# The last stage of a five-stage kernel on one core: chunk 0's matmuls interleaved with the soft gate, its spread weights in banks 4 and 5

## The chip, the core and the metric

The kernel runs on one core of a Trainium2 chip. TensorE (PE in the profile) multiplies matrices and writes to PSUM, eight banks of 128 partitions by 512 float32; PEld is its loading of weights. VectorE (DVE), ScalarE (ACT) and GpSimd (POOL) work on tiles; SyncE (SP) issues DMAs. The engines run side by side, each takes its own instructions in order, and semaphores tie them together. The metric is the device time of one execution in microseconds (us).

## The reference, cut to what matters

The reference sends a 16x16x16x64 float32 image through a self-attention over the batch, a convolutional focal block, a windowed attention, a mixture of 16 experts, a full attention per image and, last, a soft mixture of 8 small networks. Only the last part is touched:

```python
feat = jnp.mean(x, axis=0)
w = jax.nn.softmax(feat @ Wr + br, axis=-1)          # soft gate: (256 positions, 8 experts)
h = relu(_bn(einsum('bfd,edh->bfeh', x, W1) + b1))   # first layer
h = relu(_bn(einsum('bfeh,ehk->bfek', h, W2) + b2))  # second layer
y = einsum('bfeh,ehd->bfed', h, Wo) + bo             # third layer
return einsum('bfed,fe->bfd', y, w)
```

The gate depends on the position alone, not on the image, so its weights are worked out once per execution. Every expert takes part with its weight.

## The kernel before, in words

Each engine has one hand-written program. The order of the lines in an engine's block is the order of its work; nothing is rescheduled, and every dependency is a semaphore that is counted up by one instruction and awaited by another.

The last stage splits the 4096 tokens into 8 chunks of 512 and the 8 experts into 4 pairs; a pair fills the 128 partitions, so there are 32 items n = 4 * chunk + pair. For each item:

- `first` (L731 to L733): two matmuls (high and low part of the first layer's weights) into bank 0 or 1. ACT applies normalisation and relu from there into `relu1` (L1088).
- `second` (L751 to L755): one matmul in float32 (two hardware passes) into bank 2 or 3. ACT puts its normalised relu into bank 7 for even pairs and bank 6 for odd ones (L1075).
- DVE multiplies that by the spread gate weights `wsp` into `relw` (L1560) and rounds it to `relwh` (L1563). POOL takes the difference of the two into `relwl` (L1692).
- `third` (L765 to L771): two matmuls, of `relwh` and of `relwl`, which add up over the four pairs of a chunk in bank 4 or 5.

Per chunk, ACT then copies the sum to `mixC` (L1080), PE turns it back in four transposes (`fold_mix`, L774 to L778), DVE adds it to the tokens in two additions (L1549, L1551), and SP stores the result. In PE's program `third` of an item stands four items behind its `first`, so the items of chunk 0 reach their third layer within chunk 1.

Before chunk 0 stands the soft gate, once. PE multiplies the averaged features (L729), DVE and ACT make the softmax, PE transposes the weights into bank 4 (L742), DVE copies them to `wT8` (L1534). Then `weights_out` spreads them: four float32 matmuls of 256 columns (L748), one for each pair, into banks 4, 6, 4, 6. DVE copies each result to `wsp` (L1537). Two further matmuls make the weighted output bias in bank 5 (L763), which DVE adds to the tokens in four additions between chunk 0's items (L1543).

Bank 6 is also where ACT puts the second layer of odd pairs, so before the change ACT's item 1 waits until all four copies to `wsp` are done (L1071 to L1072), and PE waits for the third copy before it goes on to chunk 0's remaining matmuls (`pe.wait_ge(S("wsp_sb"), 3)`, L801).

Of the kernel before, what the change touches and what calls it, by code (L numbers as in the profile page):

```python
# [20 lines left out]
ALU = mybir.AluOpType  # L21
AX = mybir.AxisListType

B, H, W, C = 16, 16, 16, 64
P = 128
# [3 lines left out]
BH = B * H  # L29
NBP = 2 * B  # L30
BANK = 512
# [8 lines left out]
E2, NPAIR = 8, 4  # L40
# [8 lines left out]
            sel2=NPAIR * P, w2=NPAIR * P, Wo=NPAIR * C, bo=C) | {k: NPAIR for k in BN}  # L49
# [91 lines left out]
def build(nc, d, out):  # L141

    ctx = ExitStack()
    with ctx:
        sems = {}

        def S(name):
            if name not in sems:
                sems[name] = ctx.enter_context(nc.semaphore(name))
            return sems[name]  # L150
# [30 lines left out]
        PS = [ctx.enter_context(nc.psum_tensor(f"ps{i}", [P, BANK], F32)) for i in range(8)]  # L181

        early, middle, late = (sb(n, [P, sum(c.values())]) for n, c in (("early", EARLY), ("middle", MIDDLE), ("late", LATE)))
        K = {}
# [42 lines left out]
        yS = sb("yS", [P, TOK], F32R)  # L227
# [25 lines left out]
        wsp = at("wsp", [P, NPAIR, 2 * P], BASE + 7 * BIG)  # L253
        wT8 = at("wT8", [E2, 2 * P], BASE + 7 * BIG + 4096)
# [120 lines left out]
        def _(pe):  # L375
            mm, tr = pe.matmul, pe.transpose

            pe.wait_ge(S("ld_early"), 16)
            for k in range(NK):
                pe.wait_ge(S(f"ld_x{k // 2}"), 16)  # L380
                for j in range(4):
                    ins = tr(cols(PS[k], j, P), cols(xR, 4 * k + j, P), ident)
# [7 lines left out]
            for pp in range(16):  # L390
                ins = mm(PS[0][:, 0:P], cols(gS, pp, P), cols(fS, pp, P), start=(pp == 0), stop=(pp == 15))
# [339 lines left out]
            def first(q, y_i):  # L731
                mm(PS[q % 2][:, :], V1h[:, q], y_i, start=True, stop=False)
                mm(PS[q % 2][:, :], V1l[:, q], y_i, start=False, stop=True).then_inc(S("l1_ps"), 1)  # L733
# [7 lines left out]
            for r in range(2):  # L741
                ins = tr(PS[4][0:E2, r * P:(r + 1) * P], lg2[:, r * E2:(r + 1) * E2], ident)  # L742
            ins.then_inc(S("expert_ps"), 1)
            pe.wait_ge(S("expert_sb"), 4)
            def weights_out(q):
                if q >= 2:
                    pe.wait_ge(S("wsp_sb"), q - 1)
                mm(PS[4 + q % 2 * 2][:, 0:BH], K["sel2"][0:E2, q * P:(q + 1) * P], wT8[:, :],  # L748
                   start=True, stop=True).then_inc(S("wsp_ps"), 1)

            def second(n, q):  # L751
                pe.wait_ge(S("relu1_sb"), n + 1)
                if not (isinstance(n, int) and n < 2):
                    pe.wait_ge(S("relu2_ps"), n - 1)
                mm(PS[2 + q % 2][:, :], cols(K["w2"], q, P), relu1[q][:, :], start=True, stop=True).then_inc(S("l2_ps"), 1)  # L755

            weights_out(0)
            weights_out(1)
            second(0, 0)
            weights_out(2)  # L760
            weights_out(3)
            for r in range(2):
                ins = mm(PS[5][:, r * C:(r + 1) * C], wT8[:, r * P:(r + 1) * P], K["bo"][0:E2, :], start=True, stop=True)  # L763
            ins.then_inc(S("wsp_ps"), 1)

            def third(bank, n, q):
# [10 lines left out]
                    ins = tr(cols(PS[bank], j, P), cols(mixC, j, P), ident)  # L777
                ins.then_inc(S("mix_fold"), 1)  # L778

            def tail(i, odd, begun=False, added=None):  # L780

                y_i = yS[:, bass.ds(i * BANK, BANK)]
                for q in range(NPAIR):
                    n = NPAIR * i + q
                    if not (begun and q < 2):
                        first(q, y_i)
                        second(n - 1, (q - 1) % NPAIR)
                    if begun:  # L790
                        continue
                    if q == 0:
                        if added is not None:
                            pe.wait_ge(S("out_ready"), added)
                        elif isinstance(i, int) and i == 2:
                            pe.wait_ge(S("bo_added"), NK)
                    third(5 - odd, n - NPAIR, q)
                    if q == 2 and not (isinstance(i, int) and i == 1):
                        fold_mix(4 + odd, i - 1)

            pe.wait_ge(S("wsp_sb"), 3)  # L801
            tail(0, 0, begun=True)
            tail(1, 1)
            tail(2, 0)
            tail(3, 1, added=1)
# [13 lines left out]
        def _(act):  # L819
# [248 lines left out]

            def second(n, q):
                act.wait_ge(S("l2_ps"), n + 1)  # L1070
                if isinstance(n, int) and n == 1:  # L1071
                    act.wait_ge(S("wsp_sb"), 4)  # L1072
                elif not (isinstance(n, int) and n == 0):
                    act.wait_ge(S("relw_sb"), n - 1)
                act.activation(PS[7 - q % 2][:, :], PS[2 + q % 2][:, :], ACT.Relu, bias=sh2[:, q:q + 1], scale=sc2[:, q:q + 1])\  # L1075
                    .then_inc(S("relu2_ps"), 1)
# [30 lines left out]
        def _(dve):  # L1107
# [3 lines left out]
            def over(x, shape, axis):  # L1111
                return x.unsqueeze(axis).to_broadcast(shape)
# [421 lines left out]
            dve.tensor_copy(wT8[:, :], PS[4][0:E2, 0:2 * P]).then_inc(S("expert_sb"), 1)  # L1534
            for q in range(NPAIR):
                dve.wait_ge(S("wsp_ps"), q + 1)
                dve.tensor_copy(wsp[:, q, :], PS[4 + q % 2 * 2][:, 0:BH]).then_inc(S("wsp_sb"), 1)  # L1537

            def add_output_bias(k):
                if k == 0:  # L1540
                    dve.wait_ge(S("wsp_ps"), NPAIR + 1)
                tk = cols(t, k).rearrange("p (b x) -> p b x", b=4)
                TT(tk, tk, over(PS[5][:, 0:P], [P, 4, P], 1), ALU.add).then_inc(S("bo_added"), 1)  # L1543

            def add_mix(bank, i, chunks):
                dve.wait_ge(S("mix_fold"), chunks)
# [165 lines left out]
```

## Time and profile before

| what | value |
|---|---|
| median of 3 runs | 517.18 us (515.06 to 520.08) |
| the profiled execution's own time | 517.06 us |
| its span, first to last instruction | 515.2 us |
| mean granted TensorE clock over the span | 0.922 |
| PE busy (share of the span) | 458.6 us (89%) |
| DVE | 358.6 us (70%) |
| ACT | 304.9 us (59%) |
| POOL | 294.1 us (57%) |

The times are those of one program on one core; the span leaves 1.86 us of the execution's own time outside. A busy share is an average over stages with different limits. The last stage, from the gate's features to the last addition, takes up the span from about 442.7 to 513.0 us. A matmul's duration in the profile reaches from its start to a modelled end, with the pipeline's latency in it; matmuls that follow each other overlap, so what one costs is read from the distance between starts.

### The profile page before, as it was taken

The numbers are of one execution on the slowest core, as the hardware profiler recorded it, in microseconds if no ns is written. First come the engines' busy times: TensorE is split into PE (matmuls) and PEld (weight loads), VectorE is DVE, ScalarE is ACT, GpSimd is POOL, SyncE is SP. The second block draws the span as 40 slices with busy tenths as digits, with TensorE's granted clock in tenths as the row PEclk, the third lists the DMA queues.
The fourth block names the chain that finished last, engine by engine and source line by source line (L and its number), as shares of the span: only waits on it lengthen the run. The fifth ranks groups of instructions, "written<-read, shape, count | busy, mean of one in ns | idle before, by whom it ended". The sixth has DMA issues, their size and how long they took to land.

```text
span 515.2 us, 7402 instructions
## 1 busy us (share of the span) xinstructions
PE 458.6 (89%) x2151; PEld 358.0 (69%) x2151; DVE 358.6 (70%) x652; ACT 304.9 (59%) x564; POOL 294.1 (57%) x224
## 2 busy tenths in 40 slices
PE   5786999897696989999999999999878994999995
PEld 3564599775375858888887888877667884766663
DVE  1243203866757888898989898988866669487665
ACT  2102314131254377877787787878677773698883
POOL 1202459830505038988989898898965005076664
PEclk9787999999576579999999999999998996999999
DMA  6995420021000067534544454442000000000001
GB/s 235 434 297 80 81 42 0 11 73 22 0 0 1 1 260 269 226 165 180 215 177 164 173 223 174 163 163 84 0 2 2 1 1 0 1 0 20 13 20 31
DMA packets 18672, 51.59 MB, mean 100 GB/s; under 512 B 4433, under 2 KB 13265, under 8 KB 14161
## 3 DMA queue, kind: packets, MB, share of 16 engines
q1 hardware_dynamic: 18352, 50.17, 28.5%
q10 hardware_dynamic: 288, 1.05, 0.6%
q8 instruction: 15, 0.25, 0.2%
q14 instruction: 17, 0.13, 0.1%
HBM read 47.28 MB, written 1.31 MB: 94 GB/s over the span
## 4 chain that ended last, share of the span: by engine, by line
issue 32%; POOL 28%; PE 24%; DVE 11%; ACT 3%; DMA 1%; POOLq 1%; DVEq 0%; ACTq 0%
POOL hidl L1638 13%; POOL relwl L1692 6%; DVE hid L1414 2%; PE ps L684 2%; PE ps L538 2%; PE ps L452 2%; POOL sumV L1606 2%; POOL small L1622 1%; POOL prodV L1604 1%; PE ps L675 1%; POOL x1P L1594 1%; PE ps L550 1%; PE ps L400 1%; PE ps L504 1%; PE ps L527 1%
## 5 line engine op out<-in xcount | busy, mean ns | idle before, releaser
L1638 POOL TENSOR_TENSOR hidl<-hid,hidh 128x512 fp32r<-128x512 f32 x126 | 162.7, 1296 | 39.3 <-ACT hidh L968 31.4
L968 ACT ACTIVATE hidh<-hid 128x512 fp32r<-128x512 f32 x126 | 79.6, 632 | 39.2 <-DVE hid L1414 38.4
L1407 DVE TENSOR_TENSOR prod<-dsp,ps 128x512 f32<-128x512 f32 x128 | 88.0, 688 | 19.7 <-PE ps L568 7.6
L1414 DVE TENSOR_TENSOR hid<-prod,ps 128x512 f32<-128x512 f32 x128 | 87.0, 681 | 0.0
L947 ACT ACTIVATE ps<-ps 128x512 f32<-128x512 f32 x128 | 74.2, 581 | 0.0
L1622 POOL TENSOR_TENSOR small<-small 128x8 f32<-128x8 f32 x16 | 28.9, 1815 | 75.8 <-DVE small L1235 75.8
L1692 POOL TENSOR_TENSOR relwl<-relw,relwh 128x512 fp32r<-128x512 f32 x32 | 41.0, 1282 | 31.1 <-DVE relwh L1563 31.1
L563 PE MATMUL ps<-yS,W1h 128*128 128x512 f32 (+1 forms) x128 | 52.4, 410 | 1.9 <-ACT ps L947 1.9
L567 PE MATMUL ps<-yS,W2h 128*128 128x512 f32 (+1 forms) x128 | 50.9, 397 | 0.0
L568 PE MATMUL ps<-yS,W2l 128*128 128x512 f32 (+1 forms) x128 | 50.8, 397 | 0.0
L592 PE MATMUL ps<-hidh,W3hl 128*128 128x512 f32 x124 | 49.2, 397 | 1.8 <-POOL hidl L1638 1.8
L564 PE MATMUL ps<-yS,W1l 128*128 128x512 f32 (+1 forms) x128 | 50.6, 395 | 0.0
L452 PE MATMUL ps<-X,band_w 128*128 128x240 f32 (+3 forms) x240 | 48.8, 363 | 1.1 <-DMA X<-ctxC 1.1
L592 PE MATMUL ps<-hidl,W3hl 128*128 128x512 f32 x124 | 48.6, 392 | 0.0
L452 PEld LDWEIGHTS ps<-X,band_w 128*128 128x128 f32 x240 | 44.8, 189 | 4.5 <-issue 2.0
L755 PE MATMUL ps<-relu,late 128*128 128x512 f32 x64 | 32.7, 592 | 0.0
L1560 DVE TENSOR_TENSOR relw<-ps,wsp 128x512 f32<-128x512 f32 x32 | 22.1, 691 | 13.3 <-ACT ps L1075 13.2
L563 PEld LDWEIGHTS ps<-yS,W1h 128*128 128x128 f32 x128 | 24.5, 191 | 9.5 <-ACT ps L947 3.3
L592 PEld LDWEIGHTS ps<-hidh,W3hl 128*128 128x128 f32 x124 | 23.2, 187 | 11.2 <-issue 3.5
L1088 ACT ACTIVATE relu<-ps,small 128x512 f32<-128x512 f32 x32 | 24.8, 778 | 7.5 <-PE ps L733 7.0
L567 PEld LDWEIGHTS ps<-yS,W2h 128*128 128x128 f32 x128 | 24.4, 190 | 5.6 <-DVE prod L1407 0.2
L568 PEld LDWEIGHTS ps<-yS,W2l 128*128 128x128 f32 x128 | 24.5, 191 | 5.4
(250 smaller groups left out, 893.6 us busy)
## 6 DMA issues: line engine op xcount, KB each, us to landing
dsp<-dsp_rows SPq DMA_DIRECT2D x31, 1024.0 KB, 4.7
band_w<-in_band SPq DMA_DIRECT2D x1, 3584.0 KB, 21.1
band_w<-in_band SPq DMA_DIRECT2D x1, 2560.0 KB, 13.0
band_w<-in_band SPq DMA_DIRECT2D x1, 1536.0 KB, 7.4
late<-in_late SPq DMA_DIRECT2D x1, 1242.0 KB, 24.8
xR<-in_x ACTq DMA_DIRECT2D x2, 512.0 KB, 5.6
w1raw<-in_L_ffn_w SPq DMA_DIRECT2D x2, 512.0 KB, 27.6
w2raw<-in_L_ffn_w SPq DMA_DIRECT2D x2, 512.0 KB, 12.2
```

The source lines that it names most:

```text
L452: ins = mm(dst[:, :, h0:h1], band_w[:, (DY0[s] + dy) * CG + cg, :], src[:, :, h0 + off:h1 + off], start=(dy == pad), stop=(dy == taps_y[-1]))
L563: mm(PS[e % 2][:, :], W1h[:, e], y_i, start=True, stop=False)
L564: mm(PS[e % 2][:, :], W1l[:, e], y_i, start=False, stop=True).then_inc(S("h1_ps"), 1)
L567: mm(PS[2 + e % 2][:, :], W2h[:, e], y_i, start=True, stop=False)
L568: mm(PS[2 + e % 2][:, :], W2l[:, e], y_i, start=False, stop=True).then_inc(S("h2_ps"), 1)
L592: ins = mm(PS[bank][:, :], W3hl[:, e].rearrange("p l c -> p (l c)"), part[e % 4][:, :], start=(e == 0 and part is hidh), stop=(e == NE - 1 ...
L947: act.activation(PS[4 + e % 2][:, :], PS[e % 2][:, :], ACT.Silu).then_inc(S("silu_sb"), 1)
L968: act.activation(hidh[e % 4][:, :], hid[e % 4][:, :], ACT.Copy).then_inc(S("hidh_sb"), 1)
L1407: TT(prod[e % 2][:, :], dsp[e // 4][:, e % 4, :], PS[2 + e % 2][:, :], ALU.mult).then_inc(S("prod_sb"), 1)
L1414: TT(hid[e % 4][:, :], prod[e % 2][:, :], PS[4 + e % 2][:, :], ALU.mult).then_inc(S("hid_sb"), 1)
L1638: TT(hidl[e % 4][:, :], hid[e % 4][:, :], hidh[e % 4][:, :].bitcast(F32), ALU.subtract).then_inc(S("hidl_sb"), 1)
L1692: TT(relwl[q][:, :], relw[q][:, :], relwh[q][:, :].bitcast(F32), ALU.subtract).then_inc(S("relwl_sb"), 1)
```

## The change

PE's program changes between the gate's transposes and chunk 1. Before, the four spreading matmuls, item 0's second layer and the bias matmuls came first, and the first layers of items 2 and 3 and the second layers of items 1 and 2 followed behind a wait for the third copy. Now these first and second layers stand between the spreading matmuls, the wait for `wT8` comes after item 0's second layer and item 2's first layer, and the bias matmuls come last. The spread weights go to banks 5, 4, 5, 4 in place of 4, 6, 4, 6, the bias to columns 256 to 383 of bank 5 in place of 0 to 127, and ACT's wait of item 1 for the copies is gone. No instruction on a tile is added or removed. DVE's program keeps its order: four copies to `wsp`, then item 0's multiplication.

```diff
--- before.py
+++ after.py
@@ -741,11 +741,10 @@
             for r in range(2):
                 ins = tr(PS[4][0:E2, r * P:(r + 1) * P], lg2[:, r * E2:(r + 1) * E2], ident)
             ins.then_inc(S("expert_ps"), 1)
-            pe.wait_ge(S("expert_sb"), 4)
             def weights_out(q):
                 if q >= 2:
                     pe.wait_ge(S("wsp_sb"), q - 1)
-                mm(PS[4 + q % 2 * 2][:, 0:BH], K["sel2"][0:E2, q * P:(q + 1) * P], wT8[:, :],
+                mm(PS[5 - q % 2][:, 0:BH], K["sel2"][0:E2, q * P:(q + 1) * P], wT8[:, :],
                    start=True, stop=True).then_inc(S("wsp_ps"), 1)
 
             def second(n, q):
@@ -754,13 +753,19 @@
                     pe.wait_ge(S("relu2_ps"), n - 1)
                 mm(PS[2 + q % 2][:, :], cols(K["w2"], q, P), relu1[q][:, :], start=True, stop=True).then_inc(S("l2_ps"), 1)
 
+            second(0, 0)
+            first(2, yS[:, 0:BANK])
+            pe.wait_ge(S("expert_sb"), 4)
             weights_out(0)
             weights_out(1)
-            second(0, 0)
+            second(1, 1)
+            first(3, yS[:, 0:BANK])
             weights_out(2)
             weights_out(3)
+            second(2, 2)
+            pe.wait_ge(S("wsp_sb"), 3)
             for r in range(2):
-                ins = mm(PS[5][:, r * C:(r + 1) * C], wT8[:, r * P:(r + 1) * P], K["bo"][0:E2, :], start=True, stop=True)
+                ins = mm(PS[5][:, BH + r * C:BH + (r + 1) * C], wT8[:, r * P:(r + 1) * P], K["bo"][0:E2, :], start=True, stop=True)
             ins.then_inc(S("wsp_ps"), 1)
 
             def third(bank, n, q):
@@ -777,18 +782,15 @@
                     ins = tr(cols(PS[bank], j, P), cols(mixC, j, P), ident)
                 ins.then_inc(S("mix_fold"), 1)
 
-            def tail(i, odd, begun=False, added=None):
+            def tail(i, odd, added=None):
 
 
 
                 y_i = yS[:, bass.ds(i * BANK, BANK)]
                 for q in range(NPAIR):
                     n = NPAIR * i + q
-                    if not (begun and q < 2):
-                        first(q, y_i)
-                        second(n - 1, (q - 1) % NPAIR)
-                    if begun:
-                        continue
+                    first(q, y_i)
+                    second(n - 1, (q - 1) % NPAIR)
                     if q == 0:
                         if added is not None:
                             pe.wait_ge(S("out_ready"), added)
@@ -798,8 +800,6 @@
                     if q == 2 and not (isinstance(i, int) and i == 1):
                         fold_mix(4 + odd, i - 1)
 
-            pe.wait_ge(S("wsp_sb"), 3)
-            tail(0, 0, begun=True)
             tail(1, 1)
             tail(2, 0)
             tail(3, 1, added=1)
@@ -1068,9 +1068,7 @@
 
             def second(n, q):
                 act.wait_ge(S("l2_ps"), n + 1)
-                if isinstance(n, int) and n == 1:
-                    act.wait_ge(S("wsp_sb"), 4)
-                elif not (isinstance(n, int) and n == 0):
+                if not (isinstance(n, int) and n < 2):
                     act.wait_ge(S("relw_sb"), n - 1)
                 act.activation(PS[7 - q % 2][:, :], PS[2 + q % 2][:, :], ACT.Relu, bias=sh2[:, q:q + 1], scale=sc2[:, q:q + 1])\
                     .then_inc(S("relu2_ps"), 1)
@@ -1534,13 +1532,13 @@
             dve.tensor_copy(wT8[:, :], PS[4][0:E2, 0:2 * P]).then_inc(S("expert_sb"), 1)
             for q in range(NPAIR):
                 dve.wait_ge(S("wsp_ps"), q + 1)
-                dve.tensor_copy(wsp[:, q, :], PS[4 + q % 2 * 2][:, 0:BH]).then_inc(S("wsp_sb"), 1)
+                dve.tensor_copy(wsp[:, q, :], PS[5 - q % 2][:, 0:BH]).then_inc(S("wsp_sb"), 1)
 
             def add_output_bias(k):
                 if k == 0:
                     dve.wait_ge(S("wsp_ps"), NPAIR + 1)
                 tk = cols(t, k).rearrange("p (b x) -> p b x", b=4)
-                TT(tk, tk, over(PS[5][:, 0:P], [P, 4, P], 1), ALU.add).then_inc(S("bo_added"), 1)
+                TT(tk, tk, over(PS[5][:, BH:BH + P], [P, 4, P], 1), ALU.add).then_inc(S("bo_added"), 1)
 
             def add_mix(bank, i, chunks):
                 dve.wait_ge(S("mix_fold"), chunks)
```

On PE, right behind the gate's transposes (L742), this stood in the program before, with L748 `weights_out`, L755 `second`, L763 the bias, L732 and L733 `first`; `ps0` to `ps7` are the PSUM banks, and brackets name the semaphores that an instruction waits for:

```order
L748 MATMUL ps4<-wT8_158,late_51 128x256 [waits expert_sb]
L748 MATMUL ps6<-wT8_158,late_51 128x256
L755 MATMUL ps2<-relu1_0_139,late_51 128x512 [waits relu1_sb]
L748 MATMUL ps4<-wT8_158,late_51 128x256 [waits wsp_sb]
L748 MATMUL ps6<-wT8_158,late_51 128x256 [waits wsp_sb]
L763 MATMUL ps5<-late_51,wT8_158 128x64 x2
L732 MATMUL ps0<-yS_97,V1h_137 128x512 [waits wsp_sb]
L733 MATMUL ps0<-yS_97,V1l_138 128x512
L755 MATMUL ps3<-relu1_1_140,late_51 128x512 [waits relu1_sb]
```

On the same engine from the same place this stands now (L747 is `weights_out`, L754 `second`, L768 the bias):

```order
L754 MATMUL ps2<-relu1_0_139,late_51 128x512 [waits relu1_sb]
L732 MATMUL ps0<-yS_97,V1h_137 128x512
L733 MATMUL ps0<-yS_97,V1l_138 128x512
L747 MATMUL ps5<-wT8_158,late_51 128x256 [waits expert_sb]
L747 MATMUL ps4<-wT8_158,late_51 128x256
L754 MATMUL ps3<-relu1_1_140,late_51 128x512 [waits relu1_sb]
L732 MATMUL ps1<-yS_97,V1h_137 128x512
L733 MATMUL ps1<-yS_97,V1l_138 128x512
L747 MATMUL ps5<-wT8_158,late_51 128x256 [waits wsp_sb]
L747 MATMUL ps4<-wT8_158,late_51 128x256 [waits wsp_sb]
L754 MATMUL ps2<-relu1_2_141,late_51 128x512 [waits relu2_ps,relu1_sb]
L768 MATMUL ps5<-late_51,wT8_158 128x64 [waits wsp_sb]
```

The first pair of spreading matmuls has moved behind one second and one first layer, the second pair behind two of each; from item 3's second layer on, both programs read alike.

On ACT only a wait goes. Its items 0 to 2 before, with L1088 the first layer's relu and L1075 the second's:

```order
L1088 ACTIVATE relu1_0_139<-ps0,small_52 128x512 [waits l1_ps,bn_ready]
L1088 ACTIVATE relu1_1_140<-ps1,small_52 128x512 [waits l1_ps]
L1075 ACTIVATE ps7<-ps2,small_52 128x512 [waits l2_ps]
L1088 ACTIVATE relu1_2_141<-ps0,small_52 128x512 [waits l1_ps]
L1075 ACTIVATE ps6<-ps3,small_52 128x512 [waits wsp_sb,l2_ps]
```

And now, in the same place:

```order
L1086 ACTIVATE relu1_0_139<-ps0,small_52 128x512 [waits l1_ps,bn_ready]
L1086 ACTIVATE relu1_1_140<-ps1,small_52 128x512 [waits l1_ps]
L1073 ACTIVATE ps7<-ps2,small_52 128x512 [waits l2_ps]
L1086 ACTIVATE relu1_2_141<-ps0,small_52 128x512 [waits l1_ps]
L1073 ACTIVATE ps6<-ps3,small_52 128x512 [waits l2_ps]
```

Item 1's second relu no longer waits for `wsp_sb`; its place is the same.

## Rows read from the trace of the kernel before

**Rows 1.** Busy time by engine in stretches of the span, with shares and clock.

```profile
core 0: us, PE busy (x) PEld busy (x) DVE busy (x) ACT busy (x) POOL busy (x), PEclk, DMA share, GB/s
446.00:448.00 2.00, 1.73 (x6) 0.96 (x6) 1.06 (x3) 0.62 (x1) 0.00 (x0) 1.00 0.00 0
...
456.00:458.00 2.00, 2.00 (x9) 1.29 (x8) 1.93 (x4) 1.74 (x3) 1.62 (x2) 1.00 0.00 0
...
470.00:480.00 10.00, 10.00 (x37) 6.39 (x36) 6.82 (x14) 8.60 (x14) 6.76 (x6) 1.00 0.05 16
```

**Rows 2.** Timeline of PE at the stage's start: start, duration, idle before and releaser.

```profile
445.38 0.38 PE L742 MATMUL ps<-early,small 128*8 128x128 f32 x2
446.27 1.13 PE L748 MATMUL ps<-wT,late 8*128 8x256 f32 x4 [0.51 <-DVE wT L1534]
447.32 1.12 PE L755 MATMUL ps<-relu,late 128*128 128x512 f32 x2
448.38 1.12 PE L748 MATMUL ps<-wT,late 8*128 8x256 f32 x4
449.35 0.55 PE L763 MATMUL ps<-late,wT 8*128 8x64 f32 x4
449.82 0.50 PE L732 MATMUL ps<-yS,V1h 128*128 128x512 f32 x1
...
450.39 1.02 PE L755 MATMUL ps<-relu,late 128*128 128x512 f32 x2
...
451.72 1.02 PE L755 MATMUL ps<-relu,late 128*128 128x512 f32 x2
...
453.04 1.04 PE L755 MATMUL ps<-relu,late 128*128 128x512 f32 x2
...
454.84 1.02 PE L755 MATMUL ps<-relu,late 128*128 128x512 f32 x2
```

**Rows 3.** Timeline of ACT, chunk 0's first two relus.

```profile
445.17 1.45 ACT L1088 ACTIVATE relu<-ps,small 128x512 f32<-128x512 f32 x2 [0.32 <-PE ps L733]
```

**Rows 4.** Timeline of DVE from the gate's copies to chunk 1's first item.

```profile
445.80 0.41 DVE L1534 COPY wT<-ps 8x256 f32<-8x256 f32 x1 [0.54 <-PE ps L742]
447.00 0.86 DVE L1537 COPY wsp<-ps 128x256 f32<-128x256 f32 x2 [0.79 <-PE ps L748]
449.11 0.86 DVE L1537 COPY wsp<-ps 128x256 f32<-128x256 f32 x2 [1.25 <-PE ps L748]
449.88 0.68 DVE L1560 TENSOR_TENSOR relw<-ps,wsp 128x512 f32<-128x512 f32 x1
450.60 0.43 DVE L1563 CAST relwh<-relw 128x512 fp32r<-128x512 f32 x1
...
452.30 0.69 DVE L1560 TENSOR_TENSOR relw<-ps,wsp 128x512 f32<-128x512 f32 x1 [0.68 <-ACT ps L1075]
```

**Rows 5.** Timeline of POOL: items 0, 1, 2, 4 and 5.

```profile
451.10 1.28 POOL L1692 TENSOR_TENSOR relwl<-relw,relwh 128x512 fp32r<-128x512 f32 x1 [13.37 <-DVE relwh L1563]
453.53 1.29 POOL L1692 TENSOR_TENSOR relwl<-relw,relwh 128x512 fp32r<-128x512 f32 x1 [1.15 <-DVE relwh L1563]
455.19 1.28 POOL L1692 TENSOR_TENSOR relwl<-relw,relwh 128x512 fp32r<-128x512 f32 x1 [0.37 <-DVE relwh L1563]
...
458.63 1.28 POOL L1692 TENSOR_TENSOR relwl<-relw,relwh 128x512 fp32r<-128x512 f32 x1 [0.50 <-DVE relwh L1563]
460.28 1.28 POOL L1692 TENSOR_TENSOR relwl<-relw,relwh 128x512 fp32r<-128x512 f32 x1 [0.37 <-DVE relwh L1563]
```

**Rows 6.** Timeline of DVE, item 5's rounding.

```profile
459.20 1.00 DVE L1563 CAST relwh<-relw 128x512 fp32r<-128x512 f32 x1
```

**Rows 7.** The chain that ended last, in order of time: three of its steps.

```profile
437.73 13.34 issue
...
469.06 1.28 POOL relwl L1692
...
499.39 1.29 POOL relwl L1692
```

## The prediction

> **What bounds the kernel now.** I read the timeline of the last stage first, engine by engine, then the busy table by stretches, then the chain of waits. The change touches some 8 us of a span of 515.2 us, so the question is what of these 8 us lies on the path to the end.
>
> From chunk 1 on, PE sets the pace. In the busy table [rows 1] PE is busy in the whole of each stretch from 456 us on, at a granted clock of 1.00. Busy matmuls overlap, so the distance between starts decides. Item 1's second layer starts at 450.39, item 2's at 451.72: 1.33 us for one first and one second layer [rows 2]. Item 3's starts at 453.04, the next at 454.84: 1.80 us, with a third layer in between [rows 2]. A third layer is thus 0.47 us; a first layer, also two matmuls of 512 columns, I take at the same 0.47, which leaves 0.86 for a second. Every chunk then takes the same time: two of POOL's steps that are four chunks apart start at 469.06 and 499.39, 7.58 us for a chunk [rows 7], and four times 1.80 is 7.20, the rest being the four transposes. So whatever PE is early or late at chunk 1's first third layer, it is at the end.
>
> Before that, PE waits for the gate: it stands idle 0.51 us until `wT8` is there at 446.21 [rows 2, 4], and about 0.2 us before the second pair of spreading matmuls (item 0's second layer starts at 447.32 and takes 0.86, the pair starts at 448.38) [rows 2]. The busy table has PE at 1.73 of 2.00 us there [rows 1].
>
> The other chain begins with the copies to `wsp`. DVE's last two copies start at 449.11, item 0's `relw` at 449.88, its rounding at 450.60 [rows 4], POOL's `relwl` at 451.10 for 1.28 us [rows 5]. It is there at 452.38. PE gets to item 0's third layer 0.86 us behind 453.04, at **453.90** [rows 2]. The chain of `relwl` thus has 1.5 us in hand.
>
> **The change part by part.** No instruction is added or removed, and no DMA moves. PE's new order, with the prices above and, from [rows 2], 1.05 us for the first pair of spreading matmuls (446.27 to 447.32), 0.97 for the second (448.38 to 449.35) and 0.47 for the bias (449.35 to 449.82):
>
> - Item 0's second layer waits for its relu alone. ACT's first two relus take 1.45 us from 445.17 [rows 3], so the first is done at about 445.90, and a hop is some 0.1 us; PE is free from the transposes by then [rows 2]. It starts at about 446.05 and ends at 446.91; item 2's first layer ends at 447.38.
> - The first spreading pair starts at 447.38, 1.11 us later than before, and ends at 448.43. `wT8`, from 446.21, no longer holds it.
> - Item 1's second and item 3's first layer end at 449.76. The second pair follows without a wait: the first two copies start 0.73 us behind their pair (446.27 to 447.00 before [rows 2, 4]), at 448.11, and are through at 448.97. The pair ends at 450.73.
> - Item 2's second layer ends at 451.59. The bias waits for the third copy, which starts at 449.76 + 0.73 = 450.49 and takes 0.43, so it is there. The bias ends at 452.06, item 4's first layer at 452.53, item 3's second layer at **453.39**.
>
> By PE alone, item 0's third layer would start at 453.39 instead of 453.90: 0.51 us gained, out of the 0.7 us of idle time.
>
> The copies are what pays for it. The second pair of spreading matmuls starts at 449.76 instead of 448.38, so the last copies start at 450.49 instead of 449.11, 1.38 us later, and with them `relw` of item 0 (451.26), its rounding (451.98), `relwl` (452.48). DVE's order is unchanged, and item 0's `relw` stands behind all four copies. `relwl` ends at 453.76, and with a hop the third layer can start at **453.85**. That is later than PE's 453.39 and by 0.05 us earlier than before: the hand that the chain had is used up almost exactly.
>
> ACT's wait that goes is worth nothing by itself. Item 1's second relu comes in time for DVE (before, DVE waited 0.68 us for it [rows 4]), but DVE's next `relw` now comes behind a later item 0. What is late next: before, item 1's `relwl` started 2.43 us behind item 0's, item 2's 1.66 behind that [rows 5]. At 1.66 it starts at 454.14 and ends at 455.42, while PE's next third layer is due at 453.85 + 1.80 = 455.65. The margin is 0.23 us and grows by 0.14 with each item, as 1.66 is under 1.80. Bias matmuls in last place end at about 452.1 and DVE adds the first bias from about 452.3, so that hides too, by 0.2 us; if it did not, item 1's `relw` would be late by the same. The banks cost nothing: no queue and no instruction changes length with them, and the first writer of bank 4 behind them is the third layer, long after the copies.
>
> The uncertain sizes are the hops and the start at 446.05. Bounds: PE alone, -0.51 us; and, if none of the 1.38 us were hidden, +1.38. I take -0.05, near the first end, because the 1.5 us in hand are read directly from rows of the two engines; the difference of two sums of a dozen terms may be off by 0.3. Sum: the profiled execution took 517.06 us, 1.86 beyond its span and 0.12 under the median of the runs shown, 517.18; 517.06 - 0.05 is **517.0**.
>
> **The rivals.**
>
> 1. The forecast: third layer between 0.25 earlier and 0.35 later, 516.8 to 517.4. Chance 0.6.
> 2. PE alone decides. If DVE's chain is quicker than forecast (the copies or `relw` start as soon as PE's second pair lets them, with shorter hops), the gain goes to 0.51 us: 516.5. For it speaks that only 0.46 us lie between the two ends; against it, that every step of that chain was taken from the same steps before. Chance 0.2.
> 3. Slower: the chain through `relwl` is what sets the pace of the stage, and the 1.38 us come through to the end: 517.06 + 1.38 = **518.4**. The mechanism: item 5's rounding starts at 459.20 while POOL's step from 458.63 runs, and takes 1.00 us instead of 0.43; POOL's next step then starts 0.37 us behind the last [rows 5, 6]. DVE and POOL thus hold each other, at 1.65 us an item. The chain of waits runs over `relwl` as well [rows 7]. It decides from the point where `relwl` comes later than PE's slot and PE can't make it up. In the table from 470 to 480 PEld is at 6.39 of 10.00, POOL at 6.76 [rows 1]. Against it: PE's steps are 1.80 apart and without a gap, 1.65 is less, and POOL sits idle before each step for `relwh`. Chance 0.13. The Trainium skill ("Perfetto Trace Analysis", Identifying the Most-Contended Engine) says to judge TensorE not by the busy share of its matmuls but by that of its weight loads, and by what it reaches of its peak. Going by the loads, PE would have a third to spare, and this rival would be the forecast, at 518.4; the distances between starts speak against it here.
> 4. Something that moves PE by more, as the granted clock; nothing in the rows shows it from 446 us on, where it is 1.00 throughout. Chance 0.07, mostly within 1% as well. That the change doesn't do what it says I leave out: the two orders show it on PE and ACT.
>
> **How the numbers follow.** About 1% (5.2 us) is what a measurement of this kernel can tell from no change. Rivals 1 to 3 stay inside it with any price named; only the last reaches out, and single runs that lie far off. So same 0.95, faster 0.02, slower 0.03. The range must hold the spread of the runs more than the change: those shown lie 2.12 below and 2.90 above their median, 2.5 on average. A median moves less than a run; I take three quarters, 1.9, and 0.4 for the change, about what its sum may be off: 514.8 to 519.4, which takes in rivals 2 and 3.
>
> **What would show it.** Right: in the new trace item 0's second layer starts near 446.05, the spreading pairs near 447.4 and 449.8, item 0's `relw` near 451.3 and its `relwl` near 452.5; PE has a gap of about 0.4 us before item 0's third layer, which a `relwl` ends; the steps then go back to 1.80 us, and the first chunk's end shifts by under 0.4 us. Rival 2: no gap before that third layer. Rival 3: a gap before the third layers of several items in a row, and a last addition more than 1 us later. The sum is wrong if `weights_out` waits for the copies after all, or if the steps from chunk 1 on are not 1.80.

## The result, and the profile after

The changed kernel took 513.28 us (median of 22 runs, 510.84 to 517.03), the kernel before 515.18 us beside it (22 runs). The ratio is 0.9945, with a 95% interval of 0.9925 to 0.9965: a small gain, beyond its interval, where no change was forecast, and a time under the forecast range of 514.8 to 519.4. The profiled execution took 513.25 us; the view of its core:

```profile
core 0: 511.5 us, clock 0.931
```

The span is 3.7 us shorter than the 515.2 us of the execution that the forecast was made from, and the mean granted clock is 0.931 instead of 0.922. Where in the span that lies is the first surprise. The timeline of DVE, from the gate's features to item 2 and at the end (start, duration, engine, line, operation, idle before and releaser):

```profile
438.44 0.29 DVE L1520 COPY featT<-ps 128x128 f32<-128x128 f32 x1 [0.77 <-PE ps L723]
...
441.47 0.41 DVE L1532 COPY wT<-ps 8x256 f32<-8x256 f32 x1 [0.52 <-PE ps L742]
443.93 0.85 DVE L1535 COPY wsp<-ps 128x256 f32<-128x256 f32 x2 [2.04 <-PE ps L747]
446.51 0.86 DVE L1535 COPY wsp<-ps 128x256 f32<-128x256 f32 x2 [1.73 <-PE ps L747]
447.29 0.68 DVE L1558 TENSOR_TENSOR relw<-ps,wsp 128x512 f32<-128x512 f32 x1
448.00 0.43 DVE L1561 CAST relwh<-relw 128x512 fp32r<-128x512 f32 x1
448.58 0.69 DVE L1541 TENSOR_TENSOR t<-t,ps 128x512 f32<-128x512 f32 x1 [0.16 <-PE ps L768]
449.19 0.68 DVE L1558 TENSOR_TENSOR relw<-ps,wsp 128x512 f32<-128x512 f32 x1
...
508.77 0.42 DVE L1549 TENSOR_TENSOR t<-t,ps 128x256 f32<-128x256 f32 x1
```

I call the time from the start of `featT` to the end of the last addition *the stage*. Here it is 508.77 + 0.42 - 438.44 = **70.75 us**. In the traced execution of before the same two instructions (the copy at L1522 from 442.75, the addition at L1551 from 512.57 for 0.42) give **70.24 us**. So between these two executions the touched stage became 0.51 us longer, and all of the gain, and more, lies ahead of it: `featT` came 4.31 us earlier, in stages that the change does not touch.

The rows that answer to [rows 2, 5], PE and POOL:

```profile
441.68 1.12 PE L754 MATMUL ps<-relu,late 128*128 128x512 f32 x2 [0.24 <-ACT relu L1086]
...
443.20 1.13 PE L747 MATMUL ps<-wT,late 8*128 8x256 f32 x4
444.25 1.13 PE L754 MATMUL ps<-relu,late 128*128 128x512 f32 x2
...
445.78 1.13 PE L747 MATMUL ps<-wT,late 8*128 8x256 f32 x4
446.84 1.13 PE L754 MATMUL ps<-relu,late 128*128 128x512 f32 x2
447.89 0.65 PE L768 MATMUL ps<-late,wT 8*128 8x64 f32 x4
448.48 0.50 PE L732 MATMUL ps<-yS,V1h 128*128 128x512 f32 x1
...
449.04 1.02 PE L754 MATMUL ps<-relu,late 128*128 128x512 f32 x2
449.94 0.47 PE L775 MATMUL ps<-relwh,WoS 128*128 128x512 f32 x1
450.25 0.40 PE L775 MATMUL ps<-relwl,WoS 128*128 128x512 f32 x1
...
450.95 1.02 PE L754 MATMUL ps<-relu,late 128*128 128x512 f32 x2
451.84 0.47 PE L775 MATMUL ps<-relwh,WoS 128*128 128x512 f32 x1
452.15 0.40 PE L775 MATMUL ps<-relwl,WoS 128*128 128x512 f32 x1
...
452.84 1.02 PE L754 MATMUL ps<-relu,late 128*128 128x512 f32 x2
...
454.63 1.02 PE L754 MATMUL ps<-relu,late 128*128 128x512 f32 x2
...
448.51 1.29 POOL L1690 TENSOR_TENSOR relwl<-relw,relwh 128x512 fp32r<-128x512 f32 x1 [15.15 <-DVE relwh L1561]
450.41 1.28 POOL L1690 TENSOR_TENSOR relwl<-relw,relwh 128x512 fp32r<-128x512 f32 x1 [0.62 <-DVE relwh L1561]
```

The reader sees the forecast order at work: item 0's second layer starts on its relu, 3.24 us behind `featT` (forecast 3.30), the spreading pairs at 4.76 and 7.34 (forecast 4.63 and 7.01), and item 0's third layer starts at 449.94. PE waits for `relwl` before both matmuls of a third layer; it ends at 449.80, about when PE, whose second layer from 449.04 takes 0.86, is through. By the stage alone, the change should have lost half a microsecond.

### The profile page after: what moved, and what is told of

The parts are those of the page before. It is cut to its first block, busy times and chain, and to the rows that moved or that the text cites. A ratio compares the mean times of both kernels' runs of the same rounds, so it can differ in the third digit from the quotient of the medians.

```text
span 511.5 us, 7401 instructions
## 1 busy us (share of the span) xinstructions
PE 454.0 (89%) x2151; PEld 352.9 (69%) x2151; DVE 364.4 (71%) x652; ACT 305.1 (60%) x564; POOL 294.6 (58%) x224
## 3 DMA queue, kind: packets, MB, share of 16 engines
q10 hardware_dynamic: 288, 1.05, 0.6%
## 4 chain that ended last, share of the span: by engine, by line
issue 33%; POOL 28%; PE 21%; DVE 12%; ACT 3%; DMA 2%; POOLq 1%; DVEq 0%; SPq 0%; ACTq 0%
POOL hidl L1636 13%; POOL relwl L1690 6%; DVE hid L1412 2%; PE ps L684 2%; PE ps L538 2%; PE ps L452 2%; POOL sumV L1604 2%; POOL small L1620 2%; POOL prodV L1602 1%; POOL x1P L1592 1%; PE ps L550 1%; PE ps L675 1%; PE ps L400 1%; PE ps L504 1%; DVE small L1231 1%
## 5 line engine op out<-in xcount | busy, mean ns | idle before, releaser
L754 PE MATMUL ps<-relu,late 128*128 128x512 f32 x64 | 32.9, 596 | 0.2 <-ACT relu L1086 0.2
```

## The experiments

Three theories stood at the start. **Clock theory**: the gain is one of TensorE's granted clock. **Program theory**: ACT's program is one wait shorter, and something early goes otherwise for it. **Order theory**: the new order in the last stage brings the gain, in a way that one trace does not show.

### Which part of the change: e1 to e4

e1 is the kernel before, unchanged.

> The kernel before, unchanged, timed against itself. It shows what two timings of one program differ by. All theories expect a ratio of 1.000; if it is off by more than 0.2%, the 0.55% measured for the change has to be read with that. It also lists the granted clock of each run of the kernel before.

Measured: ratio 0.9992 (0.997 to 1.0014), 514.37 us. Two timings of one program agree within 0.1%, so the 0.55% stands.

e2 takes only the banks and ACT's wait; PE's wait for the third copy moves ahead of the bias matmuls with them. Its main lines:

```diff
-                mm(PS[4 + q % 2 * 2][:, 0:BH], K["sel2"][0:E2, q * P:(q + 1) * P], wT8[:, :],
+                mm(PS[5 - q % 2][:, 0:BH], K["sel2"][0:E2, q * P:(q + 1) * P], wT8[:, :],
...
+            pe.wait_ge(S("wsp_sb"), 3)
-                ins = mm(PS[5][:, r * C:(r + 1) * C], wT8[:, r * P:(r + 1) * P], ...
+                ins = mm(PS[5][:, BH + r * C:BH + (r + 1) * C], wT8[:, r * P:(r + 1) * P], ...
...
-                if isinstance(n, int) and n == 1:
-                    act.wait_ge(S("wsp_sb"), 4)
-                elif not (isinstance(n, int) and n == 0):
+                if not (isinstance(n, int) and n < 2):
```

> Only the banks move (5, 4, 5, 4, the bias behind it, ACT's wait of item 1 gone); PE's order stays as before. Order theory (the new order brings the gain): no gain, 515 us, ratio 1.000. Program theory (the program of ACT is one wait shorter, and something early in the execution goes otherwise for it): the whole gain, 513 us, ratio 0.995. Clock theory (the stages ahead of the change run at the higher clock for longer, for reasons that have nothing to do with what the last stage does): either. In the last stage itself item 0's relw starts as before and the third layers are where they were, from the last gate step to the last addition the same within 0.2 us.

Measured: 515.34 us, ratio 1.0014 (0.9987 to 1.0042). The banks bring nothing.

e3 is the changed kernel with the old banks and ACT's old wait (the matching lines of the bias and of DVE's copies are left out here):

```diff
-                mm(PS[5 - q % 2][:, 0:BH], K["sel2"][0:E2, q * P:(q + 1) * P], wT8[:, :],
+                mm(PS[4 + q % 2 * 2][:, 0:BH], K["sel2"][0:E2, q * P:(q + 1) * P], wT8[:, :],
...
-                if not (isinstance(n, int) and n < 2):
+                if isinstance(n, int) and n == 1:
+                    act.wait_ge(S("wsp_sb"), 4)
+                elif not (isinstance(n, int) and n == 0):
```

> Only PE's order moves; the banks stay 4, 6, 4, 6 and ACT's wait of item 1 for all four copies stays. Order theory: the gain, 513 us, ratio 0.995. Program theory: no gain, 515 us or a little over. In the last stage itself it is 0.4 to 0.9 us longer than before, as in the changed kernel or a little worse, because item 1's second relu waits for the copies.

Measured: 512.87 us, ratio 0.9953 (0.9928 to 0.9978). The order alone brings the whole gain.

e4 is the changed kernel with one more wait on ACT, which is long fulfilled:

```diff
-                if not (isinstance(n, int) and n < 2):
+                if isinstance(n, int) and n == 1:
+                    act.wait_ge(S("bn_ready"), 1)
+                elif not (isinstance(n, int) and n == 0):
```

> The changed kernel with one more wait on ACT, in the place of the wait that went, on a semaphore that has long been reached. Its last stage should be that of the changed kernel within 0.1 us. Order theory: the gain stays, 513 us, ratio 0.995. Program theory: the gain goes, 515 to 516 us, ratio 1.000.

Measured: 513.25 us, ratio 0.9955 (0.993 to 0.998). The program theory falls: the wait is back and the gain stays.

So PE's order does it, and yet the stage was longer with it. The traces of e1 and e2 give the answer. In e1 the stage goes from `featT` at 440.34 to the end of the addition at 513.36, 0.42 long:

```profile
440.34 0.29 DVE L1522 COPY featT<-ps 128x128 f32<-128x128 f32 x1 [0.77 <-PE ps L723]
...
513.36 0.42 DVE L1551 TENSOR_TENSOR t<-t,ps 128x256 f32<-128x256 f32 x1
```

That is **73.44 us**, 3.20 more than in the execution of the kernel before that the forecast was read from. The busy table of the same execution shows why (start and end, length, busy time of PE, PEld, DVE, ACT, POOL, then the granted clock):

```profile
443.34:444.34 1.00, 0.51 (x2) 0.47 (x3) 0.41 (x1) 0.85 (x2) 0.00 (x0) 1.00 0.00 0
445.34:446.34 1.00, 1.00 (x4) 0.36 (x3) 0.08 (x1) 0.28 (x1) 0.00 (x0) 1.00 0.00 0
446.34:447.34 1.00, 1.00 (x4) 0.82 (x3) 0.42 (x1) 0.47 (x1) 0.00 (x0) 0.50 0.00 0
451.34:452.34 1.00, 1.00 (x3) 0.73 (x3) 0.17 (x1) 0.90 (x2) 0.00 (x0) 0.50 0.00 0
452.34:453.34 1.00, 1.00 (x3) 0.34 (x1) 0.97 (x3) 0.61 (x1) 0.00 (x0) 0.59 0.00 0
453.34:454.34 1.00, 1.00 (x6) 0.61 (x4) 0.58 (x1) 0.73 (x2) 0.94 (x1) 1.00 0.00 0
```

The clock is at 1.00 (2.4 GHz) until 446.34, then at 0.50 (1.2 GHz), and back at 1.00 from about 453.2: some 6.8 us at the lower level, in which the matmuls take about twice their time. PE's own rows show its gaps and the price:

```profile
441.92 0.50 PE L732 MATMUL ps<-yS,V1h 128*128 128x512 f32 x1 [0.61 <-ACT yS L928]
...
443.83 1.13 PE L748 MATMUL ps<-wT,late 8*128 8x256 f32 x4 [0.50 <-DVE wT L1534]
...
447.47 0.95 PE L763 MATMUL ps<-late,wT 8*128 8x64 f32 x4
448.35 0.80 PE L732 MATMUL ps<-yS,V1h 128*128 128x512 f32 x1
...
449.37 1.91 PE L755 MATMUL ps<-relu,late 128*128 128x512 f32 x2
...
451.93 1.64 PE L755 MATMUL ps<-relu,late 128*128 128x512 f32 x2
```

From item 1's second layer to item 2's it is 2.56 us, against 1.33 in [rows 2]. Half of 6.8 us is 3.4, and the stage lost 3.2. What PE did before the fall: it was short of work at times (idle for 0.61 and 0.50 us, and 0.51 us busy in the microsecond from 443.34), then ran a spreading pair and item 0's second layer without a pause, and was in the second spreading pair when the clock fell.

Here the clock theory takes its form: in many executions of the kernel before, the clock falls in the last stage, and the new order of PE keeps it up. So far this rests on two traces with a fall, e1 and e2. The execution that the forecast was read from was one of the others [rows 1].

The changed kernel 3, 6 and 12 us behind `featT`, where the clock of e1 is at 1.00, 0.50 and 0.59:

```profile
441.44:442.44 1.00, 0.76 (x3) 0.49 (x3) 0.41 (x1) 0.85 (x2) 0.00 (x0) 1.00 0.00 0
444.44:445.44 1.00, 1.00 (x3) 0.49 (x3) 0.34 (x1) 0.02 (x1) 0.00 (x0) 1.00 0.00 0
450.44:451.44 1.00, 1.00 (x5) 0.56 (x3) 1.00 (x2) 0.71 (x2) 1.00 (x1) 1.00 0.00 0
```

### Is it the clock: e5 to e8

e5 leaves the order as before and gives PE two matmuls that nothing reads, in its gap before the first spreading pair:

```diff
+            mm(PS[3][:, :], V1h[:, 0], yS[:, 0:BANK], start=True, stop=False)
+            mm(PS[3][:, :], V1l[:, 0], yS[:, 0:BANK], start=False, stop=True)
             pe.wait_ge(S("expert_sb"), 4)
```

> The kernel before, in its own order and banks, with two matmuls more (a first layer of pair 0 into bank 3, which nothing reads) where PE waits for the copy to wT8. Clock theory, now in this form: in most executions of the kernel before the granted clock falls to half some 5 us after the gate's features and stays there for some 6 us, which costs the stage 3.2 us, and the change keeps it from falling by giving PE work in that gap. Then the clock stays at 1.00 here too, the stage takes 70.2 to 70.5 us and the time is 512.4 to 513.0, ratio 0.994 to 0.996. Order theory (the copies, layers and the chain behind them come in a better order): nothing is reordered here, so 515.3, ratio 1.000, with the stage at 73.4.

Measured: 511.9 us, ratio **0.9925** (0.9897 to 0.9952); the stage takes 70.25 us. The stretch from 5 to 7, 7 to 13 and 13 to 15 us behind `featT`:

```profile
442.59:444.59 2.00, 2.00 (x10) 1.25 (x8) 0.74 (x3) 0.75 (x1) 0.00 (x0) 1.00 0.00 0
444.59:450.59 6.00, 6.00 (x21) 3.49 (x20) 5.21 (x11) 4.92 (x7) 3.15 (x3) 1.00 0.00 0
450.59:452.59 2.00, 2.00 (x9) 1.29 (x8) 1.93 (x4) 1.66 (x4) 1.63 (x2) 1.00 0.00 0
```

The clock stays at 1.00, the whole gain is there, with no step reordered and more work on PE. The order theory falls: the gain needs no new order, only more work on PE at this place.

e6 is the changed kernel, held back for `wT8`:

```diff
+            pe.wait_ge(S("expert_sb"), 4)
             second(0, 0)
             first(2, yS[:, 0:BANK])
-            pe.wait_ge(S("expert_sb"), 4)
             weights_out(0)
```

> The changed kernel with PE's wait for wT8 ahead of item 0's second layer, where it stands idle for 0.5 us again; the order of all matmuls stays that of the change. Clock theory: if this gap is what lets the clock fall, it falls again and the gain goes: the stage at 73 to 74 us, 515.5 to 516, ratio 1.000 to 1.002; if the clock stays up, the stage is 0.25 us longer than the changed kernel's 70.75 and the gap alone is not it. Order theory: 513.3 to 513.5, ratio 0.996.

Measured: 512.89 us, ratio 0.9952 (0.9916 to 0.9989). The gap of 0.50 us is back, the clock stays at 1.00, and the stage takes 71.02 us, as forecast for that case. That single gap alone does not let the clock fall.

e7 is another order, with the change's banks:

```diff
             second(0, 0)
-            first(2, yS[:, 0:BANK])
             pe.wait_ge(S("expert_sb"), 4)
             weights_out(0)
             weights_out(1)
-            second(1, 1)
-            first(3, yS[:, 0:BANK])
+            first(2, yS[:, 0:BANK])
             weights_out(2)
             weights_out(3)
-            second(2, 2)
+            second(1, 1)
             pe.wait_ge(S("wsp_sb"), 3)
             ...
+            first(3, yS[:, 0:BANK])
+            second(2, 2)
```

> Another order on PE, with the change's banks: item 0's second layer, spreading pair, item 2's first layer, spreading pair, item 1's second layer, bias, item 3's first layer, item 2's second layer. PE has work in the gap, and the copies to wsp come only about 0.3 us later than before, instead of 1.4. Clock theory: clock at 1.00, the stage at about 70.0 to 70.3 us against 70.75 in the changed kernel, 512.6, ratio 0.994. Order theory, by which the late copies are part of the gain: between the two, 514, ratio 0.998.

Measured: 511.24 us, ratio 0.994 (0.9911 to 0.997), clock at 1.00, the stage 70.54 us. The copies 1.3 us earlier give 0.21 us against the changed kernel, less than the 0.45 to 0.75 expected.

e8 is the kernel before, for its trace.

> The kernel before once more, for its trace alone: whether the granted clock falls in the last stage (clock theory: more often than not, then the stage from the gate's features to the end takes 73.4 us; else 70.2).

Measured: the clock falls, the stage takes 73.45 us.

### Which work keeps it up: e9 to e14

e9 puts e5's two matmuls behind item 0's second layer and leaves the gap of 0.5 us:

```diff
             second(0, 0)
+            mm(PS[3][:, :], V1h[:, 0], yS[:, 0:BANK], start=True, stop=False)
+            mm(PS[3][:, :], V1l[:, 0], yS[:, 0:BANK], start=False, stop=True)
             weights_out(2)
```

> The kernel before with the same two extra matmuls in another place: behind item 0's second layer, where PE waits 0.2 us for the copies; the gap of 0.5 us before the first spreading pair stays. If the gap of 0.5 us alone lets the clock fall, it falls here as in the kernel before: stage 73.5 us, ratio 1.000. If it is PE's work over the whole start of the stage (any of the thinner pieces made up for), the clock stays at 1.00: stage 70.2 to 70.4, ratio 0.993 to 0.996. The last third layers have room for the 0.3 us by which the second pair of copies comes later.

Measured: 513.23 us, ratio 0.9953 (0.9921 to 0.9985), clock at 1.00, the stage 70.70 us. Work of this kind in either place keeps the clock up. The place turned out to be no gap: the copies that the second spreading pair waits for are through at 447.86 (447.00 + 0.86 [rows 4]), and PE's rows show no idle time before that pair at 448.38 [rows 2]. So the extra matmuls filled nothing; they made the stage 0.46 us longer than 70.24, about their own time, where I had expected at most 0.16. And the clock stayed up with the gap of 0.5 us as it was.

e10 fills e5's gap with a matmul on 8 rows instead of 128:

```diff
+            mm(PS[3][:, 0:BH], K["sel2"][0:E2, 0:P], K["sel2"][0:E2, 0:BH], start=True, stop=True)
             pe.wait_ge(S("expert_sb"), 4)
```

> The kernel before with the gap of 0.5 us filled for about as long as in e5, but by a float32 matmul of 256 columns on 8 rows of weights, as the spreading matmuls are, where e5's used all 128 rows. If the clock goes by the time in which PE runs any matmul, it stays up: stage 70.3, ratio 0.993 to 0.995. If matmuls on few rows are worth less to it, the clock falls as before: stage 73.5, ratio 1.000; then the spreading matmuls and the bias count with the gaps.

Measured: 516.0 us, ratio **0.9993** (0.9964 to 1.0023), an interval wholly above e5's. In its trace, though, the clock stayed at 1.00 and the stage took 70.21 us. Three more executions were traced for that.

> The kernel of e10 once more, for its trace. In e10 the traced execution kept its clock and its stage took 70.21 us, while its times (ratio 0.999) are those of a kernel whose clock falls. If matmuls on few rows are worth less, the clock falls here and the stage takes 73.4; if it stays up again, the times of e10 have another reason.

> The kernel of e10 a third time, for its trace. Its times are those of the kernel before (ratio 0.999), yet its clock stayed up in the last stage in both traced executions. If the clock falls here (stage 73.4), it falls in part of its executions, and those two were the others; if it stays up (70.2), its times lose elsewhere what the stage gains.

> As e13, a fourth execution of the same kernel: stage 73.4 with a fall of the clock, 70.2 without.

Measured: 70.20 and 70.23 us without a fall in e11 and e13, and 73.47 with one in e14, whose stretches from 5, 7 and 13 us behind `featT` are:

```profile
445.87:447.87 2.00, 2.00 (x6) 1.17 (x5) 0.52 (x2) 0.75 (x1) 0.00 (x0) 0.74 0.00 0
447.87:453.87 6.00, 6.00 (x14) 3.67 (x13) 3.14 (x7) 2.31 (x3) 1.27 (x1) 0.52 0.00 0
453.87:455.87 2.00, 2.00 (x8) 1.28 (x7) 1.46 (x4) 1.73 (x3) 1.27 (x1) 1.00 0.00 0
```

PE is busy throughout, and had been without a gap for 4.3 us before the fall (from 442.45), and the clock falls all the same. A busy PE is no sign of a clock that stays.

### How often: e12, e15, e16

e12 is the kernel before, e15 the changed kernel, e16 the kernel of e6, each for its trace.

> The kernel before a further time, for its trace: how often the clock falls in its last stage. Clock theory: it falls (73.4 us) more often than not, as in two of the three executions seen so far.

> The changed kernel once more, for its trace. Clock theory: the clock stays at 1.00 in the last stage, which takes 70.75 us as in the three traced executions of this order so far; a fall here would mean that the change only makes it rarer.

> The kernel of e6 (the changed kernel with PE held for wT8) once more, for its trace: 71.0 us for the stage without a fall, as in e6, or about 74 with one.

Measured: e12 with a fall (73.46 us), e15 (70.75) and e16 (71.00) without. All traced executions together:

| PE's work before chunk 1 | stage without a fall, us | with a fall, us | ratio in time | mean granted clock of the timed runs |
|---|---|---|---|---|
| order before (kernel before, e1, e8, e12; banks alone, e2) | 70.24 | 73.44, 73.45, 73.46; 73.47 | 1 (e1 0.9992); 1.0014 | 0.926 (e1); 0.924 |
| order changed (the change, e15; e3; e4) | 70.75, 70.75; 70.74; 70.77 | none | 0.9945; 0.9953; 0.9955 | 0.930; 0.930; 0.930 |
| the same, held for `wT8` (e6, e16) | 71.02, 71.00 | none | 0.9952 | 0.930 |
| order of e7 | 70.54 | none | 0.994 | 0.931 |
| order before, 128-row fill in the gap (e5) | 70.25 | none | 0.9925 | 0.931 |
| the same, behind item 0's second layer (e9) | 70.70 | none | 0.9953 | 0.930 |
| order before, 8-row fill in the gap (e10, e11, e13, e14) | 70.21, 70.20, 70.23 | 73.47 | 0.9993 | 0.925 |

The last column speaks for the runs that left no trace. The runs of the kernel before that were timed beside e1, e5 and e9 have a mean of 0.925, 0.925 and 0.925 (36, 29 and 23 runs). One fall of 6.8 us to half the clock takes 0.0066 off the mean over some 514 us (an estimate from e1's rows: 6.8 x 0.50 / 514). The reorderings and the 128-row fills lie 0.005 to 0.007 higher, as if most runs of the order before had the fall and few or none of theirs; the 8-row fill does not lie higher.

The traces hold one thing more. In each of them the clock is at 0.50 shortly before this stage, too, and comes back to 1.00 about 4 us ahead of `featT`. The execution that the forecast was read from, then e12:

```profile
438.40:438.50 0.10, 0.10 (x3) 0.10 (x3) 0.00 (x0) 0.10 (x1) 0.00 (x0) 0.91 0.00 0
...
433.70:433.80 0.10, 0.10 (x3) 0.10 (x2) 0.00 (x0) 0.10 (x1) 0.00 (x0) 0.84 0.00 0
```

A mean of 0.91 in 0.10 us puts the return at 438.42, 4.33 us ahead of `featT` (442.75); in e12 it is at 433.73, 4.32 ahead (438.05). Read so in every trace, this distance sorts the order before, with and without the 8-row fill: 4.33 to 4.42 us in the four executions without a fall (before, e10, e11, e13), 4.00 to 4.32 in the five with one (e1, e2, e8, e12, e14). The reorderings and the 128-row fills were met at 4.06 to 4.31 in eight of nine executions (e3 at 4.39), where the order before always fell, and none of them fell. So they were not merely caught at a lucky moment. The sorting was seen only behind the runs, and the two groups touch within 0.01 us, which is as fine as the rows can be read.

## Why the prediction was wrong

**The step that failed is the last rival's**: the clock was waved aside because "nothing in the rows shows it from 446 us on, where it is 1.00 throughout" [rows 1]. That was true of one execution and not of the program. In four of five traced executions of the order before, the clock falls to 0.50 in this stage and costs 3.20 to 3.23 us; in none of the nine traced executions of the reorderings (the change, e3, e4, e6, e7, e15, e16) and of the 128-row fills (e5, e9) does it. Set against the 0.51 us that the new order loses otherwise, the gain of an execution that would have had the fall is 73.44 - 70.75 = 2.7 us. The measured ones are 1.9 us by the medians and 2.8 by the ratio. e5 shows that it is the clock, since there the order and the chain of copies stay as they were.

**The starting value was 2.0 us too high.** Forecast 517.0 and measured 513.28 lie 3.7 us apart. Of these 1.9 are the gain between the medians, and 2.0 come from the base: the sum started from 517.06 beside a median of 517.18 of three runs, and 22 runs of the same kernel have 515.18. The range was made from the spread of those three. The forecast's own 0.18 under its median takes off the rest. Set around 515.18, a range of the same width would have held the measured time, and the mechanism would have been as wrong.

The rows held a hint: PE was idle 0.51 us [rows 2] at the start of this stage, and the three runs shown lay 5 us apart, which nothing in the argument explained. The Trainium skill ("TensorE: Matmul & The Clock Gate", What's actually happening) says that the gate's watch runs on freely and does not start over with a kernel, so that the same kernel meets it differently from one execution to the next. The traces agree: the same program with and without a fall, 70.24 and 73.45 us. The same page (A second HAM failure mode) has the clock go up and down through short idle times between groups of matmuls. This stage has such gaps, of 0.61 and 0.50 us in e1, but no run shows them to be the cause: e6 and e9 keep both and their clock stays at 1.00.

**Time lost and time found elsewhere.** The 4.31 us by which `featT` came earlier in the first pair of traces is no effect of the change: in traced executions of the kernel before alone, `featT` lies between 438.05 (e12) and 444.37 (e8). In that first pair the clock differs ahead of the stage as well: from 150 to 160 us it is at 0.57 before and 0.84 after, from 385 to 395 at 0.83 and 1.00.

**The sum for the stage** was off by 0.56 us (forecast 0.05 earlier, measured 0.51 later, both without a fall). One reading was wrong from the start: the 0.2 us before the second spreading pair is no idle time. The copies were through 0.52 us before that pair (447.86 and 448.38 [rows 2, 4]), and the 0.27 us by which PE's 1.73 falls short of 2.00 [rows 1] are the end of the gap before 446.27. So 0.51 us could be gained, not 0.7. The mis-sized terms are PE's. From item 0's second layer (441.68) to the end of item 3's (449.04 + 0.86 = 449.90) PE took 8.22 us, forecast 453.39 - 446.05 = 7.34. A second and a first layer between spreading pairs took 1.52 (441.68 to 443.20) and 1.53 (444.25 to 445.78) instead of 1.33; item 2's second layer before the bias 1.05 instead of 0.86; the bias 0.59 instead of 0.47; item 4's first layer 0.56 instead of 0.47; the second spreading pair 1.06 instead of 0.97. The 0.86 and 0.47 came from a place where 128-row matmuls follow each other; here they meet matmuls of 8 rows, and each change of the kind adds about 0.1 us (the supposed 0.2 us of idle time was such a pair of changes). The second spreading pair is 7.34 behind `featT` instead of 7.01, the copies and `relwl` with it (448.51, 10.07 behind `featT`, forecast 9.73). So item 3's second layer, the last before chunk 1's third layers, starts 10.60 us behind `featT` (449.04), before 10.29 (453.04 [rows 2]): 0.31 us late by PE. The rest is `relwl`. From that second layer to the next it is 1.91 us and then 1.89, before 1.80 and 1.79, since items 0 and 1 reach their third layers just behind their `relwl` (449.80 and 449.94; 450.41 + 1.28 = 451.69 and 451.84): 0.11 and 0.10 us. Together 0.52, and the stage is 0.51 longer. For item 1 a second term was taken as hidden and was not: the bias matmuls start at 447.89, DVE waits 0.16 us for them (448.58), and item 1's `relwl` comes 1.90 us behind item 0's, not 1.66.

**Point by point, what held.** PE's program does what the two orders say. The copies moved by 1.7 us against `featT` where 1.4 was forecast, and used up the time in hand, as it said; but PE's gap of 0.4 us before item 0's third layer shrank to some 0.1 us, since PE itself was 0.8 us later than forecast. The banks and ACT's wait cost nothing (e2: 73.47 against 73.44 in e1). From item 5's second layer on PE's steps are 1.79 us again (452.84 to 454.63), so rival 3, by which the pace would be POOL's, falls: `relwl` came 1.7 us later against `featT` and moved the end by 0.2. The rule of the Trainium skill ("Perfetto Trace Analysis", Identifying the Most-Contended Engine) that stood beside it would have given 518.4; the measurement decides against it for this stage. Rival 2's gain did not come either: PE and the chain are late together.

**What stays open.** What in PE's work keeps the clock up is not settled. Two matmuls on 128 rows do, in the gap or outside it; a matmul on 8 rows that fills the gap for about the same time leaves the times as before. But the two fills differ in more than rows (two matmuls of 512 columns in one pass each, against one of 256 columns in two passes), and no run parts these. Why three of the four traced executions with the 8-row fill had no fall while their times gained nothing is only partly explained: they lie with the order before by the distance at which the clock came back, and by the mean clock of the 12 timed runs most of those had the fall. Whether a late `featT` (442.01 to 442.82 in these three and in the execution of before without a fall, 438.05 to 440.87 in four of the five with one) comes together with such a distance is not shown.

**Versions with a shorter stage.** e5 and e7 have the shortest stages without a fall seen, 70.25 and 70.54 us against 70.75 for the change; their ratios, 0.9925 and 0.994, are lower than the change's 0.9945, but the intervals overlap, so that either is faster than the change is not shown.

## What to carry to other kernels

A profile is one execution: where TensorE has idle pieces, the granted clock read there may be that of the lucky execution, so trace the same program several times and compare the length of the one stage before pricing a change of a microsecond. Work for TensorE in a stretch where it is short of it can be worth more than the time it takes, through the clock of the next microseconds, even where it fills no gap (e9); matmuls that nothing reads show on the chip whether that is so, before any order is rewritten. A median of three runs is no base for a forecast of a few microseconds: here 19 more runs moved it by 2.0 us. A price per matmul holds for its neighbours: take it from a place where matmuls of the same kind stand around it.

## What the runs showed of the hardware that I had not expected

The granted clock fell for 6 to 7 us with no more than short gaps on PE ahead of it (0.61 and 0.50 us in e1), and did so while PE was running without a pause (1.00 of 1.00 us busy just before 446.34 in e1). Two matmuls of 512 columns on 128 rows, 0.5 us of work that nobody needs, kept it up and made the kernel 0.75% faster (e5). A matmul on 8 rows in the same place, for about the same time, did not change the time (e10, ratio 0.9993). And going between matmuls of 8 and of 128 rows cost about 0.1 us each time (a second layer between two 8-row groups 1.06 us, 447.32 to 448.38 [rows 2], and 0.86 among 128-row ones).
